# Attention scores from a two-part float32r stack, two heads on the halves of TensorE's rows, in a transformer block on eight cores

### What does this kernel compute?

```python
qkv = x @ w_qkv.T + b_qkv                 # x: (16, 1024, 256), 16 heads of 16
q, k = _rope(q, k)                        # pairs (even, odd) turned by cos/sin of the position
scores = einsum('bhtd,bhsd->bhts', q, k) / sqrt(16)
scores = where(causal, scores, -inf)
out = softmax(scores) @ v                 # per head, then heads joined
attention = out @ w_out.T + b_out

result = x @ base_w.T + base_b
gating = softmax(x @ router_w.T + router_b).astype(bfloat16)     # 8 experts
ffn = result + einsum('bsr,erd,bse->bsd', x @ lora_A, lora_B, gating) * 2.0
```

### Which lines change?

- q and k are split into two float32 parts: high, rounded to float32r, and the rest. A stack has 48 rows per head (high and low of one against high, high, low of the other), plus two rows for the maximum. Two heads stand on partitions 0 to 63 and 64 to 127 and are multiplied by matmuls on the halves of the rows, in float32r.
- One pool of eight PSUM banks; a table gives each step its bank or two. Maxima, exponentials and v projections take two banks at once, so one instruction of VectorE or ScalarE covers up to 1024 columns.
- The causal mask of the maxima is added by float32r matmuls of 64 rows each.
- cos and sin come as 16 rows (8 angles each) and are spread to 128 partitions by a selecting matmul, in place of two loaded tables of 128 rows. The rows of ones come from a small tile by DMA.
- Three sets of stack tiles (q and k) are used in turn, in place of four.
- Each engine has its own written order of steps, in place of common slots. All eight q and k products of a sequence are rotated on VectorE; the drain of the product with v is on ScalarE throughout.

```diff
-PARTS = 3
-STACK = 6 * DH
-MROWS = STACK + PARTS
+HL = 2
+STACK = 3 * DH
+MROWS = STACK + HL
+ROWS64 = 64
+PAIRS = QH // 2
+SETS = 3
...
-        parts = [sb(f"parts{n}", [P, PARTS, 2, HALF], bf16) for n in range(2)]
-        qs = [sb(f"qs{g}", [MROWS, QH, T], bf16) for g in range(QUADS)]
-        ks = [sb(f"ks{g}", [MROWS, QH, T], bf16) for g in range(QUADS)]
+        qs = [sb(f"qs{n}", [P, PAIRS, T]) for n in range(SETS)]
+        ks = [sb(f"ks{n}", [P, PAIRS, T]) for n in range(SETS)]
...
-        exp_ps = [ctx.enter_context(nc.psum_tensor(f"exp_ps{n}", [P, HALF], f32)) for n in range(EXP_RING)]
-        max_ps = [ctx.enter_context(nc.psum_tensor(f"max_ps{n}", [P, HALF], f32)) for n in range(MAX_RING)]
-        pv_ps = ctx.enter_context(nc.psum_tensor("pv_ps", [P, HALF], f32))
-        misc = ctx.enter_context(nc.psum_tensor("misc", [P, HALF], f32))
+        psum = ctx.enter_context(nc.psum_tensor("psum", [P, NBANK, HALF], f32))
...
-            def max_bank(n):
...
-                for k, h in enumerate(heads):
-                    last = nc.tensor.matmul(bank[:, k * w:(k + 1) * w], qs[g][0:STACK, h, i * P:(i + 1) * P], ks[g][0:STACK, h, key0:key0 + w], start=True, stop=not diag)
-                    if diag:
-                        last = nc.tensor.matmul(bank[:, (k + 1) * w - P:(k + 1) * w], identb[:], maskb[:], start=False, stop=True)
+            def max_scores(q, m):
...
+                for n, p in enumerate(pairs):
+                    for a in range(2):
+                        rows = slice(ROWS64 * a, ROWS64 * a + STACK)
+                        last = nc.tensor.matmul(bank[:, a, n * w:(n + 1) * w], fr(qset[rows, p, i * P:(i + 1) * P]), fr(kset[rows, p, key0:key0 + w]),
+                                                start=(n == 0), stop=not diagonal, skip_group_check=True)
+                if diagonal:
+                    for n in range(2):
+                        for a in range(2):
+                            rows = slice(ROWS64 * a, ROWS64 * (a + 1))
+                            dst = bank[:, a, 0:len(pairs) * w].rearrange("p (n w) -> p n w", w=w)[:, :, w - P:w]
+                            last = nc.tensor.matmul(dst, fr(identr[rows, n, :]), fr(maskr[rows, n, :]).unsqueeze(1).broadcast_to([ROWS64, len(pairs), P]),
+                                                    start=False, stop=(n == 1), skip_group_check=True)
...
-                for at, h, jj, f in todo:
-                    w = HALF - f
-                    last = nc.tensor.matmul(ps[:, at:at + w], ks[g][0:MROWS, h, jj * P:(jj + 1) * P], qs[g][0:MROWS, h, t0 + f:t0 + HALF], start=True, stop=True)
+                for at, n, jj, f in todo:
+                    for a in range(2):
+                        rows = slice(ROWS64 * a, ROWS64 * a + MROWS)
+                        last = nc.tensor.matmul(bank[:, a, at:at + HALF - f], fr(kset[rows, n, jj * P:(jj + 1) * P]), fr(qset[rows, n, t0 + f:t0 + HALF]),
+                                                start=True, stop=True, skip_group_check=True)
...
-                nc.scalar.activation(pt[n % PT_RING][:], all_banks[EXP_BANK[n]][:], ACT.Exp, scale=SCORE_SCALE).then_inc(exped, 1)
+                nc.scalar.activation(pt_of(q, r)[:], bank_of("E", q, r), ACT.Exp, scale=SCORE_SCALE).then_inc(signal["act", "E"], 1)
...
-                nc.vector.tensor_reduce(pmax[:, heads[0]:heads[-1] + 1, i, c], bank_of(OPERATION["MAX", 0, n])[:, 0:len(heads) * w].rearrange("p (h w) -> p h w", w=w),
-                                        AX, ALU.max).then_inc(max_reduced, 1)
+                src = bank_of("MAX", q, m)[:, :, 0:len(pairs) * w].rearrange("p a (n w) -> p a n w", w=w)
+                nc.vector.tensor_reduce(pmax[:, :, pairs[0]:pairs[-1] + 1, i, c], src, AX, ALU.max).then_inc(signal["dve", "MAX"], 1)
...
+            def expand_angles(n):
...
+                nc.tensor.matmul(bank, sel_angles[:, table, :], angles[:, half * HALF:(half + 1) * HALF], start=True, stop=True).then_inc(signal["pe", "CS"], 1)
```

More of the change, by code:

```diff
@@ L66 @@
[L66 to L87, removed]
@@ L230 @@
-assert all(OPERATION[step] < OPERATION["T", 1, 0] for step in OPERATIONS if step[0] in ("QK", "V", "F") and step[1] == 0)
-assert all(ORDER["gates", 0, 0] < ORDER["V", 1, i] for i in range(BLK)) and all(ORDER["norm", 0, c] < ORDER["stats", 1, d] for c in range(4) for d in range(4))
-def turn(kind, b, idx):
-    return sum(1 for (k, *_), n in ORDER.items() if k == kind and n <= ORDER[kind, b, idx])
-def product_turn(b, u):
-    units = sorted((v for v in ORDER if v[0] == "rotated" and v[1:] not in ON_VECTOR["products"]), key=ORDER.get)
-    return units.index(("rotated", b, u)) + 1
@@ L245, in attention_ffn_block @@
-def attention_ffn_block(nc, x_in, wqk_in, bqk_in, wv_in, bvb_in, br_in, base_in, wout_in, lora_in, bo_in, bb_in, cos_in, sin_in, ones_in, out):
-    f32, bf16, u32 = mybir.dt.float32, mybir.dt.bfloat16, mybir.dt.uint32
+NPV = len(PV_UNITS)
+DIAGONAL = [r for r, (kind, half, j, _) in enumerate(REGIONS) if j >= 4 * half]
+PV_OF = [next(u for u, unit in enumerate(PV_UNITS) if r in unit[3]) for r in range(NREG)]
+PV_FIRST = [0, next(u for u, unit in enumerate(PV_UNITS) if unit[0] == 1)]
+PV_LAST = [PV_FIRST[1] - 1, NPV - 1]
@@ new lines, with piece_of @@
+E_FIRST = [0, PV_UNITS[PV_FIRST[1]][3][0]]
+MAXES = []
+for _i in range(BLK):
+    for _c, _key0, _w in [(0, 0, min(_i + 1, HBLK) * P)] + ([(1, HALF, (_i - HBLK + 1) * P)] if _i >= HBLK else []):
+        MAXES += [(_i, _c, _key0, _w, p) for p in ([(0, 1)] if _w <= HALF // 2 else [(0,), (1,)])]
+NMAX = len(MAXES)
+NMAX0 = sum(1 for m in MAXES if m[0] < HBLK)
+PIECES = [(0, (0,)), (0, (1,))] + [(q, (0, 1)) for q in range(1, NQ)]
+def piece_of(q, half):
+    return next(p for p, (pq, halves) in enumerate(PIECES) if pq == q and half in halves)
@@ new lines, with engine_of, banks_needed @@
+PLACE = {}
+TURN = {}
+for _engine, _order in ORDER.items():
+    _seen = {}
+    for _n, _step in enumerate(_order):
+        assert (_engine, _step) not in PLACE, (_engine, _step)
+        _seen[_step[0]] = _seen.get(_step[0], 0) + 1
+        PLACE[_engine, _step] = _n
+        TURN[_engine, _step] = _seen[_step[0]]
+def engine_of(*step):
+    return next(e for e in ("act", "dve", "pool", "sp") if (e, step) in PLACE)
+def banks_needed(kind, b, idx):
+    return 2 if kind in ("V", "MAX", "E", "SS") or (kind, b, idx) == ("O", B - 1, 2) else 1
@@ new lines @@
+FILLS = [s for s in ORDER["pe"] if s[0] in ("T", "CS", "QK", "V", "VB", "GT", "F", "MAX", "MT", "E", "O", "SS") or (s[0] == "PV" and s[2] in PV_FIRST)]
+BANKS_OF, BEFORE = {}, {}
+_held, _at = {}, 0
+for _step in FILLS:
+    BANKS_OF[_step] = sorted(int(BANKS[_at + n]) for n in range(banks_needed(*_step)))
+    _at += len(BANKS_OF[_step])
+    BEFORE[_step] = sorted({_held[n] for n in BANKS_OF[_step] if n in _held})
+    _held.update({n: _step for n in BANKS_OF[_step]})
+assert _at == len(BANKS)
@@ L247, in attention_ffn_block @@
+def attention_ffn_block(nc, x_in, wqk_in, bqk_in, wv_in, bvb_in, br_in, base_in, wout_in, lora_in, bo_in, bb_in, angles_in, out):
+    f32, f32r, bf16 = mybir.dt.float32, mybir.dt.float32r, mybir.dt.bfloat16
     ALU, ACT, AX = mybir.AluOpType, mybir.ActivationFunctionType, mybir.AxisListType.X
@@ new lines, in bank_of, with values_of, unit_of, rot_of @@
+        def bank_of(kind, b, idx):
+            banks = BANKS_OF[kind, b, idx]
+            if len(banks) == 1:
+                return psum[:, banks[0], :]
+            return psum[:, banks[0]:banks[1] + 1:banks[1] - banks[0], :]
+        def values_of(q, half):
+            return bank_of("PV", q, PV_FIRST[half])
+        def unit_of(b, u):
+            return b * UNITS + u
+        def rot_of(b, u):
+            return rots[unit_of(b, u) % ROTS]
+        def fr(ap):
+            return ap.bitcast(f32r)
@@ L461, in evacuation_at, with slot, pt_of, rotated_sums @@
-        def evacuation_at(s):
-            if s == ALL_SLOTS:
-                return LASTQ, 1, False
-            q, r = divmod(s, NREG)
-            if 0 <= s and r == LAG + HALF_END[0] + 1:
-                return q, 0, s > TAIL
-            return (q - 1, 1, s > TAIL) if s >= NREG and r == LAG else None
+        def slot(q, r):
+            return q * NREG + r
+        def pt_of(q, r):
+            return pt[slot(q, r) % PT_RING]
+        def rotated_sums(eng, ops, b, u):
+            rot = rot_of(b, u)
+            for eo in range(2):
+                eng.wait_ge(*made("QK", b, 2 * u + eo))
+            sig, _ = made("sum", b, u)
+            ops.tensor_tensor(rot[:, :, 0, :], rot[:, :, 0, :], rot[:, :, 1, :], ALU.add).then_inc(sig, 1)
@@ L558, in half_out @@
+            def half_out(q, half):
+                b, g = divmod(q, QUADS)
                 hh = g // 2
                 if g == 0 and b > 0:
-                    for c in range(half * 2, half * 2 + 2):
-                        wait_filled(sp, "O", b - 1, c)
-                sp.wait_ge(evacuated, q * 2 + half + 1)
-                if q == 0:
```

(213 more changed lines are left out.)

1234 lines of the change are left out of this document (519 added, 715 removed), and 21 rows, old and new, of tables (MAX_COUNTS, PROLOGUE, SLOT_TASKS).

### Where does the old version spend its time?

One profiled execution on the slowest core, in us unless ns is written; L12 is line 12 of the kernel. 1 busy time (PEld: TensorE's weight loads), 2 busy tenths in 40 slices (PEclk: granted clock), 3 DMA queues, 4 the chain that ended last, 5 costly groups with the idle time before them and its releaser, 6 DMA issues.

```text
span 375.1 us, 6414 instructions; the slowest of 8 cores (367.2 to 375.1 us)
## 1 busy us (share of the span) xinstructions
PE 338.2 (90%) x2207; PEld 171.7 (46%) x2207; DVE 271.1 (72%) x506; ACT 192.5 (51%) x376; POOL 132.6 (35%) x256
## 2 busy tenths in 40 slices
PE   5896769778949999999998998986999999999996
PEld 4464333327536454444433433423655544454364
DVE  4785998997846869878897987777488789632214
ACT  2131114462316775656685855664265577658940
POOL 4220344595011463476157603303140043144120
PEclk9997888998987999999999999898799999999999
DMA  7965337022280074150940375949201100200103
GB/s 185 292 172 167 80 63 107 20 68 58 63 134 19 1 117 80 33 157 22 141 82 4 79 110 159 179 79 167 59 1 45 45 4 14 87 20 9 38 0 114
DMA packets 25320, 30.72 MB, mean 82 GB/s; under 512 B 4580, under 2 KB 17212, under 8 KB 25276
## 3 DMA queue, kind: packets, MB, share of 16 engines
q1 hardware_dynamic: 25288, 30.31, 36.6%
HBM read 19.65 MB, written 8.50 MB: 75 GB/s over the span
## 4 chain that ended last, share of the span: by engine, by line
PE 60%; DMA 15%; DVE 11%; SPq 7%; issue 3%; POOL 2%; ACT 1%; ACTq 0%; DVEq 0%
PE pv_ps L802 14%; PE exp_ps L777 12%; PE max_ps L744 9%; PE max_ps L675 5%; DVE pmax L1078 5%; DMA rsum_dram<-su_inv 4%; PE max_ps L719 4%; DMA qs<-parts_dram 3%; DMA sc<-rsum_dram 3%; SPq L544 3%; PE misc L744 3%; PE max_ps L706 2%; PE max_ps L746 2%; PE max_ps L682 2%; DMA parts_dram<-parts 1%
## 5 line engine op out<-in xcount | busy, mean ns | idle before, releaser
L956 ACT ACTIVATE pt<-exp_ps 128x512 f32<-128x512 f32 x276 | 149.5, 597 | 96.3 <-PE exp_ps L777 95.5
L1078 DVE TENSOR_REDUCE pmax<-max_ps 128x1 f32<-128x512 f32 (+3 forms) x218 | 134.1, 652 | 31.5 <-PE max_ps L746 22.7
L777 PE MATMUL exp_ps<-qs,ks 99*128 99x512 bf16 (+3 forms) x368 | 99.7, 331 | 4.4 <-DVE bo L1033 2.2
L1228 POOL TENSOR_SCALAR_AFFINE_SELECT pt<-pt 128x256 f32<-128x256 f32 (+1 forms) x160 | 57.4, 366 | 123.5 <-ACT pt L956 120.2
L744 PE MATMUL max_ps<-ks,qs 96*128 96x512 bf16 (+3 forms) x277 | 83.8, 337 | 13.4 <-DMA qs<-parts_dram 10.9
L802 PE MATMUL pv_ps<-pt,v_aug 128*17 128x512 f32 (+3 forms) x768 | 78.0, 493 | 2.2 <-POOL pt L1228 1.5
L777 PEld LDWEIGHTS exp_ps<-qs,ks 99*128 99x128 bf16 x368 | 32.7, 99 | 48.6 <-ACT pt L956 16.8
L1078 DVE TENSOR_REDUCE pmax<-misc 128x1 f32<-128x512 f32 (+3 forms) x75 | 49.1, 654 | 3.3 <-PE misc L744 2.3
L744 PEld LDWEIGHTS max_ps<-ks,qs 96*128 96x128 bf16 x277 | 27.7, 101 | 48.8 <-issue 13.2
L746 PE MATMUL max_ps<-maskb,identb 128*128 128x128 bf16 x185 | 37.1, 227 | 0.0
L802 PEld LDWEIGHTS pv_ps<-pt,v_aug 128*17 128x17 f32 x768 | 15.5, 96 | 31.4 <-issue 22.8
(11 more groups left out here) (151 smaller groups left out, 360.6 us busy)
## 6 DMA issues: line engine op xcount, KB each, us to landing
parts_dram<-parts SPq DMA_DIRECT2D x24, 256.0 KB, 3.4
ks<-parts_dram SPq DMA_DIRECT2D x42, 128.0 KB, 4.8
qs<-parts_dram SPq DMA_DIRECT2D x7, 384.0 KB, 8.7
x<-x_in_dram SPq DMA_DIRECT2D x8, 256.0 KB, 8.6
qs<-parts_dram SPq DMA_DIRECT2D x7, 256.0 KB, 6.5
oc<-oev SPq DMA_DIRECT2D x56, 32.0 KB, 2.0
sc<-rsum_dram SPq DMA_DIRECT2D x14, 128.0 KB
out_dram<-x SPq DMA_DIRECT2D x6, 256.0 KB, 2.3
```

The lines of the kernel that those rows point to most:

```text
L777: last = nc.tensor.matmul(ps[:, at:at + w], ks[g][0:MROWS, h, jj * P:(jj + 1) * P], qs[g][0:MROWS, h, t0 + f:t0 + HALF], start=True, stop= ...
L956: nc.scalar.activation(pt[n % PT_RING][:], all_banks[EXP_BANK[n]][:], ACT.Exp, scale=SCORE_SCALE).then_inc(exped, 1)
L1078: nc.vector.tensor_reduce(pmax[:, heads[0]:heads[-1] + 1, i, c], bank_of(OPERATION["MAX", 0, n])[:, 0:len(heads) * w].rearrange("p (h w) - ...
L1228: nc.gpsimd.affine_select(out=blocks, in_=blocks, compare_op=ALU.is_ge, fill=0.0, base=0, pattern=[[0, n], [1, P]], channel_multiplier=-1) ...
```

### How long did it take before?

| what | value |
|---|---|
| time, median of 2 runs | 376.58 us (373.85 to 379.31) |
| profiled execution, own time | 376.83 us |
| its span, slowest core | 375.1 us (cores 367.2 to 375.1) |
| granted TensorE clock, cores | 0.945 to 0.963 |
| TensorE busy | 338.2 us, 90%, 2207 instructions |
| VectorE busy | 271.1 us, 72%, 506 |
| ScalarE busy | 192.5 us, 51%, 376 |
| GpSimd busy | 132.6 us, 35%, 256 |
| moved by DMA | 30.72 MB, 25320 packets |

### Did it help?

Run time went down by 11.8%.

The changed kernel takes 332.06 us (median of 11 runs) against 375.86 us (10 runs): 43.8 us less. The ratio is 0.882 (95% interval 0.8785 to 0.8855); ratios leave out the runs in which a die was held at a lower clock. The profiled execution's cores span 323.0 to 328.5 us, at granted clocks of 0.968 to 0.987 (before: 0.945 to 0.963).

The account below looks back on a forecast made before the run. TensorE bounds 150 to 300 us, VectorE close behind: about 125 us for those 150, some 40 us saved over the whole kernel; about 3 us back at the start, about 4 lost to bank waits; 338 us, range 315 to 362.

Parts of the forecast that it names:

- TensorE sets the pace, and scores and maxima are its largest share: From 150 to 300 us TensorE is busiest, 141.9 of 150 us; scores, maxima and masks stream about 135 us overall.
- The halves run side by side, float32r at about the bfloat16 rate: Scores and maxima: two heads stream together on the array's row halves at bfloat16 speed, halving both to 30 us each.
- Scores, maxima and mask fall from 135 to 74 us, 61 less: TensorE streaming over 32 heads: 30 + 30 + 13 = 74 us in place of about 135.
- The masks stay at 13 us: Mask columns added to the maxima on TensorE: 32,768 columns, unchanged at 13 us while scores and maxima halve.
- VectorE comes next and eats a third of the gain: From 150 to 300 us VectorE needs about 112 us, TensorE 113; so evenly loaded, they run at most nine tenths.
- The start gives back 3 us, by smaller tables and a shorter splitting chain: Kernel start: a shorter splitting chain and 1 MB less of tables give about 3 us back.
- New waits on the shared banks cost 4 us: Shared PSUM banks: new waits there take about 4 us.
- float32r at half rate as the way to a slower kernel: Scores, maxima and mask: half-rate streaming makes 74 us 148, kernel about 388 us; chance of slower 0.16.

### Why was the prediction right, and where its steps missed?

The change took the kernel from 375.86 to 332.06 us, and the main cause is that two heads, of 48 or 50 rows each, stream side by side on the two halves of TensorE's rows. With both heads of a pair put on the same half and nothing else altered (the second head's result is left out), the kernel took 562.75 us; a pair of 512 columns cost TensorE 0.57 us in place of 0.34 or 0.29. Part of those 231 us is clock, since the granted clock fell from 0.98 to between 0.64 and 0.72; at equal clock (span times mean granted clock, an estimate) the difference is about 50 us.

A second, smaller part is idle time of TensorE. In the two traces the span fell by 46.6 us: 34.5 us less in scores, maxima and mask, 18.4 us less idle, 0.9 us less in the product with v, and 7.2 us more in all else, where spreading cos and sin is new with 7.1 us. Of the 18.4 us, 16.2 lie in the first 120 us, where projections and feed-forward products now stand in gaps of the old order. No run isolates this part.

- **TensorE sets the pace, and scores and maxima are its largest share: right.** It was busy 141.9 of the 150 us from 150 to 300 us before and 145.1 after. With all maxima and exponentials cut back to 512 columns per instruction, 9.5 us more of VectorE and 9.3 us more of ScalarE moved the time to 336.65 us only.
- **The halves run side by side, float32r at about the bfloat16 rate: right in kind.** A pair in float32r costs less than two bfloat16 matmuls in a row (0.43 us), at its shortest 0.23 us. The Trainium skill (TensorE: Matmul & The Clock Gate, "Part 3: Packing small matmuls") says that matmuls on different row groups run concurrently; the traces agree, with 0.57 us for a pair on one half against 0.29 to 0.34 us on two.
- **Scores, maxima and mask fall from 135 to 74 us, 61 less: this is the term that was mis-sized.** They fell from 159.9 to 125.4 us, 34.5 less, of which about 7 us are clock (weighted by the clock granted to each operation, an estimate, the 159.9 us are 152.7 and the 125.4 stay). The forecast priced every matmul as a bare stream, which was already too little for the kernel before, and priced a pair at 0.21 us; its median is 0.34. Four-byte words make up most of that excess: read as bfloat16, a pair took 0.24 us, and TensorE had another 20 us less to do. The likely place is the load of weights, 185 ns in place of 94; no run isolates it. With bfloat16 words scores and maxima still took 82.6 us, where the forecast had 61; that remainder stays without a cause shown. The Trainium skill (TensorE: Matmul & The Clock Gate, "Weight-path perf modes") lets the fast weight load apply only where the type is not float32; the 185 ns against 94 ns agree.
- **The masks stay at 13 us: missed.** They went from 20.3 to 25.4 us, now as 384 matmuls of 64 rows in place of 256 of 128 rows.
- **VectorE comes next and eats a third of the gain: too pessimistic, and this offset the miss above.** The forecast let two evenly loaded engines run at nine tenths. TensorE ran at 97% from 150 to 300 us, with more left to do than forecast. VectorE's reductions fell by 11 us where 13 were forecast, at 0.1 us for each instruction saved; cutting them back to 512 columns cost 0.06 us for each instruction added (9.5 us for 160). What comes next was seen when TensorE had 20 us less to do: the kernel only went to 325.95 us, and TensorE's idle time rose from 18.5 to 35.8 us. VectorE was nearly as busy as TensorE there from 110 to 200 us, but from 150 to 300 us ScalarE was as busy as VectorE (112.5 and 111.8 of 150 us), so which of them comes next is not settled.
- **The start gives back 3 us, by smaller tables and a shorter splitting chain: too small, and the reason not borne out.** With the two tables of cos and sin loaded whole the kernel took 331.3 us, no difference, and the first exponential's scores even begin 28 us later than before (82.5 against 54.6 us). What the first 120 us did give is idle time: TensorE was idle for 26.0 us there before and for 9.8 us after. It waited 10.9 us in the whole of the kernel before for stacks to come back from DRAM, and never after; whether the shorter chain or the work now placed ahead of it did this was not isolated.
- **New waits on the shared banks cost 4 us: not isolated.** No run changes the banks alone; TensorE's idle time as a whole fell.
- **float32r at half rate as the way to a slower kernel: it did not happen.** At half rate a pair would take at least 0.43 us; half of the pairs took 0.34 or less.

So the sign and the main cause were right. That 332 us lies only 6 us from the forecast of 338 is in part luck: the work taken off TensorE was forecast nearly twice too large, while the forecast put the gain at the start at 3 us and was too pessimistic about the engines' waiting for one another. The clock was not forecast at all. The mean granted clock rose from 0.945 to 0.963 before to 0.968 to 0.987 after; with each operation weighted by its clock, TensorE's work fell from 322.8 to 303.7 us at full clock, while its busy time fell from 338.2 to 310.0 us, so about 9 us are clock. This is an estimate, it lies within the sums above, and no run isolates it.

What the new order and the shared banks are worth by themselves was not run. The kernel with bfloat16 words and both heads on one half comes nearest: 348 to 358 us of span times clock, like the 351 to 358 us of the kernel before. There TensorE had some 20 us more to do at full clock, above all in the mask, and was idle for 11.3 us in place of 36.9, but a slow TensorE also waits less for others.

### What carries over to other kernels?

Where the contraction is 64 rows or fewer, try two independent products on the two halves of the rows: here that was worth far more than wider instructions or a smaller load. Price a pair by a start-to-start time measured with its weight loads, above all for four-byte words, and not by its columns alone. Once it is in, look for the next engine at once: the second 20 us taken from TensorE brought 6. Split the whole span of the engine that sets the pace into work and idle time, since the idle time of the start can hide a second gain. And where an experiment changes how TensorE is used, read its granted clock before its time.

### What was not expected of the hardware?

TensorE's clock fell with TensorE fully busy. With both heads of each pair on the same 64 rows the granted clock was 0.50 (1.2 GHz) for the 180 us from 160 to 340 us in the bfloat16 form, while TensorE was busy 180.0 of 180 us; it had been busy 132.7 of the 140 us before that at a clock of 0.98. In the float32r form it was 0.54 over the 140 us from 160 to 300 us, after 0.81 from 60 to 95 us, with TensorE busy all the time. With the same instructions, in number and size, on both halves it was 1.00 from 150 to 300 us in float32r and 0.99 in bfloat16. The Trainium skill (TensorE: Matmul & The Clock Gate, "Part 1: The HAM clock gate") has activity release the lower clock and idleness bring it back; here the measurement differs, since there was no idleness. The half on which the second head runs is the only edit between the kernels of each comparison, so that edit brought the lower clock; by what way, no run here shows.
